# Graph-attention kernel on Trainium2: edge rows laid out by tile once on VectorE, Q-row stores issued ahead of the feature loads, and a gather ring of 20 slots for 16

**Profiler page.** How to read it: one execution, slowest core, us unless ns; L and a number is a source line. 1 busy time by engine, 2 the same in 40 slices (tenths; PEclk the granted TensorE clock), 3 DMA queues, 4 the chain that set the end, 5 groups by cost and what they waited for, 6 DMA issues and landing times.

```text
span 2901.9 us, 38997 instructions
## 1 busy us (share of the span) xinstructions
PE 1783.7 (61%) x10344; PEld 1498.6 (52%) x10345; DVE 1484.3 (51%) x3784; ACT 1374.0 (47%) x3293; POOL 1582.9 (55%) x1628
## 2 busy tenths in 40 slices
PE   6166755665665656665665656566566666666666
PEld 5055644554554545555554555555554555555555
DVE  4154445554554555555555555555455554545557
ACT  4154544444454444444444444444444544444445
POOL 2645555555555555555555555555555555555550
PEclk9577677777777777777777777777777777767777
DMA  8345444444444444444444444444444444444441
GB/s 246 114 118 168 126 120 121 123 123 120 120 126 121 120 119 122 124 121 118 120 126 121 122 122 121 122 122 126 121 117 120 127 122 120 125 120 121 122 117 37
DMA packets 281901, 358.35 MB, mean 123 GB/s; under 512 B 144624, under 2 KB 177599, under 8 KB 281682
## 3 DMA queue, kind: packets, MB, share of 16 engines
q0 software_dynamic: 77376, 211.39, 24.6%
q1 hardware_dynamic: 203730, 144.18, 18.8%
q10 hardware_dynamic: 576, 0.26, 0.0%
HBM read 339.69 MB, written 15.97 MB: 123 GB/s over the span
## 4 chain that ended last, share of the span: by engine, by line
PE 60%; issue 35%; another core or an unknown queue 2%; DVE 1%; DMA 1%; ACT 1%; DVEq 0%; ACTq 0%; SPq 0%
PE psW L626 22%; PE psE L606 19%; PE psT L590 9%; PE psF L598 6%; PE psQ L616 3%; PE psE L553 1%; DMA near_table<-kv 0%; DVE acc L935 0%; DMA w_e<-in_L_gnn_WE_dram 0%; ACT kv L709 0%; ACT q_stage L730 0%; DMA q_table<-q_stage 0%; ACT kv L708 0%; ACT q_stage L724 0%
## 5 line engine op out<-in xcount | busy, mean ns | idle before, releaser
L492 POOL DMA_INDIRECT kv<-kv_table,src_idx x1612 | 1579.3, 980 | 1206.5 <-DVE msg L986 743.4
L626 PE MATMUL psW<-msg,hot 128*128 128x136 f32 x3224 | 677.5, 373 | 1009.0 <-issue 1006.2
L626 PEld LDWEIGHTS psW<-msg,hot 128*128 128x128 f32 x3224 | 588.0, 265 | 1042.4 <-issue 1040.6
L1002 DVE TENSOR_TENSOR acc<-psW,acc 64x136 f32 x806 | 239.4, 297 | 1032.7 <-remote 831.1
L763 ACT ACTIVATE attrT<-psT 128x512 f32<-128x512 f32 x403 | 240.3, 596 | 835.8 <-remote 812.6
L606 PE MATMUL psE<-w_e,attrT 128*128 128x128 f32 x3224 | 574.7, 332 | 0.3 <-DVE prod L965 0.3
L606 PEld LDWEIGHTS psE<-w_e,attrT 128*128 128x128 f32 x3224 | 491.8, 234 | 131.0 <-issue 131.0
L752 ACT ACTIVATE hot<-iota,local 128x128 f32<-128x128 f32 x1612 | 508.8, 386 | 0.0
L965 DVE TENSOR_TENSOR prod<-kv,psE 128x512 f32<-128x512 f32 x403 | 275.2, 683 | 244.5 <-issue 202.4
L775 ACT ACTIVATE msg<-clipped 128x32 f32<-128x32 f32 x403 | 92.4, 229 | 557.9 <-DVE clipped L981 419.1
L590 PE MATMUL psT<-ident,attr 128*128 128x128 f32 x1612 | 341.5, 352 | 9.0 <-ACT attrT L763 9.0
(11 more groups left out here) (103 smaller groups left out, 373.7 us busy)
## 6 DMA issues: line engine op xcount, KB each, us to landing
attr<-in_edge_attr_dram SPq DMA_DIRECT2D x403, 256.0 KB
kv<-kv_table,src_idx POOLq DMA_INDIRECT x1612
q_near<-q_table SPq DMA_DIRECT2D x403, 32.0 KB
kv_table<-kv_stage SPq DMA_DIRECT2D x12, 512.0 KB, 3.8
q_table<-q_stage SPq DMA_DIRECT2D x12, 384.0 KB
hot<-in_x_dram SPq DMA_DIRECT2D x12, 256.0 KB, 4.2
xT<-in_x_dram SPq DMA_DIRECT2D x8, 384.0 KB
out_dram<-xT SPq DMA_DIRECT2D x45, 64.0 KB
```

The lines of the kernel that those rows point to most:

```text
L492: nc.gpsimd.indirect_dma_start(out=kv[:, g % RINGS, t, :], out_offset=None, in_=kv_table, in_offset=bass.IndirectOffsetOnAxis(ap=src_idx[: ...
L626: last = nc.tensor.matmul(psW[:, g % 2, 0:MW], hot[:, g % HOTS, t, :], msg[:, g % MSGS, t, :], start=(t == 0), stop=(t == TILES - 1))
```

**Old kernel.**

| what | value |
|---|---|
| median of three runs | 2911.94 us |
| the profiled execution, its span | 2903.65 us, 2901.9 us |
| busy: TensorE, weight loads, VectorE, ScalarE, GpSimd | 1783.7, 1498.6, 1484.3, 1374.0, 1582.9 us |
| mean granted TensorE clock | 0.738 |
| first gather starts | 51.21 us |
| 64th gather (the ring of 16 is full) starts | 130.83 us |
| last store of Q rows is issued | 144.34 us |
| first score product (VectorE, line 965) starts | 158.03 us |

**Reference program.**

```python
Qh, Kh, Vh = (h @ WQ), (h @ WK), (h @ WV)        # each reshaped to (N, 8, 16)
Eh = (edge_attr @ WE).reshape(-1, 8, 16)
score = einsum('ehd,ehd,ehd->eh', Kh[src], Qh[dst], Eh) / 4
score = exp(clip(score, -5.0, 5.0))
wV = segment_sum(Vh[src] * score[:, :, None], dst)
Z = segment_sum(score, dst)
out = layernorm(x + (wV / (Z[:, :, None] + 1e-6)).reshape(N, 128))
```

**Patch.** The permutation of edges from partition order into tile order, which ScalarE made in both feature activations and TensorE by strided reads in the turn of the local places, is made by VectorE when it first reads the destinations. The repeated edges are masked with a constant row and a maximum on VectorE. SyncE issues the stores of Q rows right after the near_table store: the three small stores of the places come after the third Q chunk, the loads of features after the eighth. K and V weights count on a semaphore of their own, the first indices come early, the turned places go through other PSUM banks, and the ring has 20 slots, of which seven hold scratch rows and four serve as K and V staging during the prologue.

```diff
@@ -14,7 +14,7 @@
 TURN = 8
-RINGS = 16
+RINGS = 20
 NEAR = 42
...
@@ -108,7 +108,6 @@
         kv = sb("kv", [P, RINGS, TILES, 2 * dim])
-        kv_stage = sb("kv_stage", [P, KV_STAGES, CW, 2 * dim])
         q_stage = sb("q_stage", [P, Q_STAGES, CW, PARTS, dim], BF16)
...
@@ -155,20 +154,25 @@
         rows = acc[:, :, :].rearrange("p w m -> p (w m)")
-        local_rows = rows[:, 0:GC * GROUP].rearrange("p (c e) -> p c e", c=GC)
         dst_rows = rows[:, 0:GC * GROUP].bitcast(I32).rearrange("p (c e) -> p c e", c=GC)
...
         main = rows[:, 2 * GC * GROUP:3 * GC * GROUP].rearrange("p (c e) -> p c e", c=GC)
-        spare = kv[:, RINGS - 5:RINGS, :, :].rearrange("p s t d -> p (s t d)")
+        repeated = msg[:, 0, :, :].rearrange("p t m -> p (t m)")[:, 0:GROUP]
+        SPARE = 7
+        kv_stage = kv[:, RINGS - SPARE - KV_STAGES:RINGS - SPARE, :, :]
+        spare = kv[:, RINGS - SPARE:RINGS, :, :].rearrange("p s t d -> p (s t d)")
         square = spare[:, 0:GC * GROUP].rearrange("p (c e) -> p c e", c=GC)
-        feat_rows = spare[:, GC * GROUP:GC * GROUP * 5 // 2].bitcast(BF16).rearrange("p (c f e) -> p c f e", c=GC, f=3)
+        local_rows = spare[:, GC * GROUP:2 * GC * GROUP].rearrange("p (c e) -> p c e", c=GC)
+        place_ints = spare[:, GC * GROUP:2 * GC * GROUP].bitcast(I32).rearrange("p (c e) -> p c e", c=GC)
+        feat_rows = spare[:, 2 * GC * GROUP:GC * GROUP * 7 // 2].bitcast(BF16)\
+            .rearrange("p (c f e) -> p c f e", c=GC, f=3)
         psT = pb("psT", [P, GROUP])
...
         psX = [psT, psF]
-        turn_bank = [psQ[:, 0, :], psQ[:, 1, :], psT[:, :], psF[:, :]]
+        turn_bank = [psQ[:, 0, :], psQ[:, 1, :], psW[:, 0, :], psW[:, 1, :]]
...
@@ -309,7 +316,10 @@
-            for c in range(XBUFS):
+            load_x(0)
+            sp.dma_start(src_idx[:, 0:2, :], src[0:2 * GROUP].rearrange("(u p t) -> p u t", u=2, p=P).bitcast(U32))\
+                .then_inc(idx_first, 16)
+            for c in range(1, XBUFS):
                 load_x(c)
...
@@ -332,22 +342,26 @@
                         .then_inc(kv_stored[c % KV_STAGES], 16)
-                if c == CH - 4:
-                    for b in range(3):
+                if c == 0:
+                    load_indices(0)
+                elif c == CH - 4:
+                    for b in range(1, 3):
                         load_indices(b)
...
             sp.dma_start(near_table.rearrange("(c p) f e -> p c f e", p=P), feat_rows).then_inc(near_stored, 16)
-            sp.wait_ge(places_ok, 1)
-            for row in range(3):
-                sp.dma_start(table[0:1, row, COLUMN[row]:COLUMN[row] + G], place_rows[row:row + 1, :])\
-                    .then_inc(places_in, 16)
-            sp.wait_ge(near_stored, 16)
-            for k in range(2):
-                load_feats(k)
             for c in range(CH):
+                if c == 3:
+                    sp.wait_ge(places_ok, 1)
+                    for row in range(3):
+                        sp.dma_start(table[0:1, row, COLUMN[row]:COLUMN[row] + G], place_rows[row:row + 1, :])\
+                            .then_inc(places_in, 16)
+                elif c == 8:
+                    sp.wait_ge(near_stored, 16)
+                    for k in range(2):
+                        load_feats(k)
                 w0, n = c * CW, chunk_windows(c)
...
@@ -473,29 +487,37 @@
-            pool.wait_ge(prep, 8)
-            last = local_rows[:, GC - 1, :]
-            nc.gpsimd.affine_select(out=last, in_=last, compare_op=ALU.is_ge, fill=REPEATED_EDGE,
-                                    base=LAST_ROW * 2 * GROUP - REPEATED, pattern=[[1, GROUP]],
-                                    channel_multiplier=-2 * GROUP).then_inc(masked, 1)
+            nc.gpsimd.memset(repeated, 0.0).then_inc(repeated_set, 1)
+            pool.wait_ge(repeated_set, 1)
+            nc.gpsimd.affine_select(out=repeated.rearrange("p (t q) -> p t q", t=TILES),
+                                    in_=repeated.rearrange("p (t q) -> p t q", t=TILES), compare_op=ALU.is_ge,
+                                    fill=REPEATED_EDGE, base=LAST_ROW * 2 * GROUP - REPEATED,
+                                    pattern=[[1, TILES], [TILES, P]], channel_multiplier=-2 * GROUP)\
+                .then_inc(repeated_ok, 1)
             def gather(g):
-                if g % TURN == 0:
+                if g == 0:
+                    pool.wait_ge(idx_first, 16)
+                elif g == 2:
+                    pool.wait_ge(idx_in[0], 16)
+                elif g % TURN == 0:
                     pool.wait_ge(idx_in[g // TURN % 4], (g // TURN // 4 + 1) * 16)
+                if g == 0:
+                    for i in range(KV_STAGES):
+                        pool.wait_ge(kv_stored[i], 16 * len(range(i, CH, KV_STAGES)))
                 if g == G - 1:
...
                     pool.wait_ge(msg_ok, g - RINGS + 1)
-                if g == RINGS - 5:
+                if g == RINGS - SPARE:
                     pool.wait_ge(near_stored, 16)
+                    pool.wait_ge(unturned, 1)
                 for t in range(TILES):
...
-            for i in range(KV_STAGES):
-                pool.wait_ge(kv_stored[i], 16 * len(range(i, CH, KV_STAGES)))
             for g in range(G):
...
@@ -524,34 +546,41 @@
-                pe.wait_ge(masked, 1)
-                pe.wait_ge(xT_ok, CH)
+                pe.wait_ge(prep, 9)
                 for t in range(TILES):
                     for c in range(GC):
-                        edges = local_rows[:, c, :].rearrange("g (p t) -> g t p", t=TILES)[:, t, :]
-                        last = nc.tensor.transpose(turn_bank[t][:, c * P:(c + 1) * P], edges, ident[:, :])
+                        last = nc.tensor.transpose(turn_bank[t][:, c * P:(c + 1) * P],
+                                                   local_rows[:, c, t * P:(t + 1) * P], ident[:, :])
                 last.then_inc(turned, 1)
...
-                pe.wait_ge(prep, 11)
+                pe.wait_ge(prep, 12)
                 for c in range(GC):
-                    last = nc.tensor.matmul(psW[0:3, 0, c * P:(c + 1) * P], place_cols[:, c, :], ident[:, :],
+                    last = nc.tensor.matmul(psQ[0:3, 0, c * P:(c + 1) * P], place_cols[:, c, :], ident[:, :],
                                             start=True, stop=True)
                 last.then_inc(turned, 1)
...
@@ -674,14 +701,16 @@
         def _(act):
-            weights = ((w_kv[:, 0:dim], wk), (w_kv[:, dim:2 * dim], wv), (w_q[:, :], wq), (w_e[:, :], we))
-            for to, weight in weights:
+            for to, weight in ((w_kv[:, 0:dim], wk), (w_kv[:, dim:2 * dim], wv)):
+                act.dma_start(to, weight).then_inc(w_kv_in, 16)
+            for to, weight in ((w_q[:, :], wq), (w_e[:, :], we)):
                 act.dma_start(to, weight).then_inc(w_in, 16)
...
@@ -693,21 +722,15 @@
...
                     act.wait_ge(near_ok, 1)
-                nc.scalar.activation(in_tiles(feat_rows[:, c, 0, :]), by_tile(near[:, c, :]), ACT.Copy, bias=-1.0)
-                nc.scalar.activation(in_tiles(square[:, c, :]), by_tile(near[:, c, :]), ACT.Square,
-                                     bias=minus_one[:, 0:1]).then_inc(squared, 1)
+                nc.scalar.activation(feat_rows[:, c, 0, :], near[:, c, :], ACT.Copy, bias=-1.0)
+                nc.scalar.activation(square[:, c, :], near[:, c, :], ACT.Square, bias=minus_one[:, 0:1])\
+                    .then_inc(squared, 1)
...
@@ -734,10 +757,10 @@
                     copy_kv(c - 1)
-                if CH - 8 <= c < CH - 4:
-                    near_features(c - (CH - 8))
-                elif c >= CH - 4:
-                    square_high(c - (CH - 4))
+                if 6 <= c < 6 + GC:
+                    near_features(c - 6)
+                if 7 <= c < 7 + GC:
+                    square_high(c - 7)
             copy_turned()
...
@@ -857,8 +887,8 @@
                 for c in range(GC):
-                    last = nc.vector.tensor_scalar(near[:, c, :], dst_rows[:, c, :], base_col[:, c:c + 1], None,
-                                                   ALU.subtract)
+                    last = nc.vector.tensor_scalar(in_tiles(near[:, c, :]), by_tile(dst_rows[:, c, :]),
+                                                   base_col[:, c:c + 1], None, ALU.subtract)
                 last.then_inc(prep, 1)
...
@@ -875,21 +905,28 @@
                 if half == 0:
-                    nc.vector.tensor_scalar(dst_rows, dst_rows, P - 1, None, ALU.bitwise_and).then_inc(prep, 1)
+                    for c in range(GC):
+                        last = nc.vector.tensor_scalar(in_tiles(place_ints[:, c, :]), by_tile(dst_rows[:, c, :]), P - 1,
+                                                       None, ALU.bitwise_and)
+                    last.then_inc(prep, 1)
                 else:
                     dve.wait_ge(prep, 6)
-                    nc.vector.tensor_scalar(local_rows, dst_rows, 1.0, None, ALU.add).then_inc(prep, 1)
```

(85 more changed lines are left out.)

**Outcome.** The kernel now needs 0.62% more time.

The changed kernel takes 2930.59 us, the median of 11 runs (2926.71 to 2936.95), beside 2911.94 us for the kernel before in its own 11 runs (2904.58 to 2925.66). The ratio is 1.0062, 95% interval 1.0046 to 1.0079. The profiled execution took 2917.39 us with a span of 2915.6 us, 13.7 us over the span before; both profiled executions (2917.39 and 2903.65 us) were shorter than every one of the 11 timed runs of their kernel, and the medians lie 18.65 us apart. Ratios are those recorded for each comparison; the quotient of two medians can differ from them by up to 0.2%.

What follows compares the result with a forecast made beforehand. The prediction took the loop as not limited by the ring, since GpSimd waits for VectorE to free slots, and the change as acting at both ends: 2911.9 + 5 - 12 = about 2905 us; predicted 2904, range 2880 to 2918.

Steps and rivals of the forecast that it cites:

- The Q stores are held up by the gathers: Start: ScalarE's waits for Q stores, up to 21.3 us, 69.3 in all, were read as caused by GpSimd's gathers.
- The start costs 5 us, the delay of the first scores: Start: with 80 gathers ahead, the first scores were put at about 163 us, 5 later than before.
- The gain that was set against the gathers: Start, against 17 us of delay: 4 to 5 us in K and V chunks, Q stores 8 to 10 us earlier.
- The tail gives back 11 to 12 us: End: four more groups run without gathers, about 4.0 us each against 6.8 to 6.9, saving 11 to 12 us.
- More slots give no faster period: Loop over groups: slots are full nearly always, so the period stays about 6.8 us a group; no term in the sum.
- The other side: Q stores held up until the 80th gather, half the tail gain: +17 - 6, about 2923 us; slower had 0.19.

**Why the prediction was wrong.**

The cause of the slowdown is the ring of 20. With the ring alone put back to 16 the kernel took 2904.94 us, 0.9975 of the kernel before, while the changed kernel came out at 1.0062, 1.0054 and 1.0052 of it in three comparisons. The rest of the change is a small gain. In the two profiled executions that are compared the changed kernel is 13.7 us longer: 17.0 up to VectorE's 31st score product, 10.2 in the next 350 groups, and 13.5 given back behind them. Two steps of the prediction failed: its price for the start (5 us) and its reason that more slots leave the loop's period as it is (0 us).

- **The Q stores are held up by the gathers: right.** With no gather made before all Q rows were stored, the last Q store was issued at 78.14 us and not at 142.08, and the longest wait for a Q store in that stretch was 4.9 us where it had been 21.3. It isn't the DMA's bandwidth: in the changed kernel the DMA moved 119 to 125 GB/s at a 0.41 to 0.42 share from 80 to 140 us, while ScalarE waited, and 287 GB/s at 0.87 from 40 to 60 us. The Trainium skill, DMA: Bandwidth & Descriptors, section SWDGE vs HWDGE vs iDMA, says that transfers issued by GpSimd and by SyncE feed different queues inside each DMA engine, served in turn; a DMA share of 0.42 agrees with there being room for both.
- **The start costs 5 us, the delay of the first scores: this step failed.** The first score came at 162.8 us, 4.8 later, as forecast (with luck: two further profiles had 156.3 and 149.1 us), but it isn't the end of the start. The first groups run beside the stalls and the next gathers, and the 31st score came 17.0 us later than before, in the further profiles 11.0 and 8.4. The term was sized at the wrong event: 5 us stood where 8 to 17 were measured. The gain that was set against the gathers was small: the Q stores began 7.3 us earlier (48.07 us for 55.35, forecast 8 to 10), the last was issued 2.3 us earlier.
- **The tail gives back 11 to 12 us: right.** Four groups at 6.861 us are 27.4 us, and the stretch behind the last gather grew by 15.0 (83.7 to 98.7): 12.4 us. (The forecast took about 4.0 us a group without gathers; each of the four added 15.0 / 4 = 3.75.) Counted from the 381st score it is 13.5, in the further profiles 13.8 and 14.5.
- **"More slots give no faster period", and the sum took it as unchanged: this step failed too.** It wasn't faster, it was slower. Between the 31st and the 381st score the three profiles of the changed kernel took 10.2, 13.1 and 12.8 us more than the kernel before; the ring of 16 took 0.1 less, and 20 slots with at most 16 groups gathered ahead 2.2 more. The timed runs show that the whole slowdown hangs on the ring's depth; how much of it comes through this stretch, and how, isn't shown, as said below.
- **The other side was put at 2923 us** by 80 gathers that delay the scores by 17 and a tail that gives back half. The 17 us came, by the 31st score if not at the first; the tail gave back all that was forecast and not half; the time was worse, 2930.6 us, and in the profiles it is the middle that neither sum had.

So the start's 17.0 and the tail's 13.5 nearly cancel in the compared profiles, where the sum had 5 and 12; in the two further profiles the start was smaller, and the two ends together gained 2.8 and 6.1 us. What the extra gathers cost in all can be said in timed runs. Beside the changed kernel at 2921.4 us on one chip, GpSimd held at group 16 until all Q rows were stored gave 2911.63, and 20 slots with at most 16 groups gathered ahead 2909.81: 10 and 12 us less. Where the held kernel saves them isn't shown: it makes its 16 further gathers right behind the Q stage, and in its two profiles the 31st score comes 15.4 and 17.2 us later than in the kernel before, no sooner than in the changed kernel. A second part stays open: with the same 16 groups ahead, 20 slots took 1.0024 of the kernel before (1.0004 to 1.0044) and 16 slots 0.9975 (0.996 to 0.9989), on two chips. Why the buffer of 20 would cost that wasn't found.

Nor was it shown what lengthens the middle. It doesn't follow the depth alone: a ring of 12 took 11.2 us more there than the kernel before, and the ring of 20 with the old order of SyncE's stores 0.1 less. Two profiles of one kernel, a ring of 20 with GpSimd held at group 16, took 21.5 and 0.5 us more. Each of these is one execution, so of the middle only this is measured, that it was long in all three profiles of the changed kernel.

That gathering ahead isn't free is shown, if not by what path. When 92 gathers ran in a row beside the loop, VectorE waited 32.8 and 33.1 us at a time and only four groups' products started between 93 and 185 us. A group costs 6.86 us with its gathers and, as an estimate, (98.7 - 83.7) / 4 = 3.75 us without: moving its four gathers (5.0 us) to the prologue saves 3.1 us at the end and takes up to 5.0 from a start that is on the path (8.4 to 17.0 us for four groups in three profiles, 2.1 to 4.3 each). A ring of 12 shows the same from the other side: its start was 19.3 us shorter than that of the kernel before and its tail 10.4 longer; with a middle 11.2 longer its time was 0.9988 of it (0.9968 to 1.0009), no difference that was measured.

**What to carry over.**

Where the trace shows that one engine's burst holds the others, prefetching deeper doesn't hide its work but moves it; count it as an exchange between the stage it goes to and the stage it leaves, each at its own marginal price. A ring that is always full is no reason to call its depth harmless: measure depth alone before it is bundled with other edits, since here it turned a gain of 0.25% into a loss of 0.5 to 0.6%. Price a start where the loop has reached its period, not at its first event: here the first score showed 4.8 us of 17.0. And before the middle of one trace is read as a cause, take a second trace of the same kernel; here two differed by 21 us over 350 groups.

**What was not expected of the hardware.**

- While GpSimd made gathers back to back (92 in a row, one each 1.25 us), the other engines nearly stood still. VectorE waited up to 33.1 us for a signal of another engine, and TensorE spaced matmuls of 0.27 us by up to 2.5 us of idle time, and ScalarE waited 63.8 us once, while the DMA share was 0.39 to 0.41 and moved 111 GB/s. The Trainium skill, SBUF — State Buffer, section Who interferes with whom, states that only VectorE and GpSimd contend for SBUF ports and that TensorE and ScalarE wait for nobody there. TensorE and ScalarE stood still here as well, so contention for those ports doesn't by itself account for what these traces show, unless they only waited for others; the cause wasn't found.
- The length of one stall doesn't follow the number of gathers in a row. ScalarE's longest wait in the Q stage was 21.4, 21.4 and 21.3 us in the changed kernel with 12, 16 and 20 slots (48, 64 and 80 gathers); within the 92 gathers VectorE's were 12.5, 32.8 and 33.1 us, and 32.1 and 32.0 us before the first score in two profiles of the changed kernel. What more gathers move is the end of the start: with 12, 16 and 20 slots the 31st score came at 329.1, 348.9 and 365.4 us, and the last Q store was issued at 125.6, 143.7 and 142.1.
- Profiled executions of one kernel differ in the middle of the loop as much as kernels do: a ring of 20 with GpSimd held at group 16 had spans of 2927.3 and 2906.3 us in two, and all of that lies between its 31st and 381st scores (21.0 us). The granted clock over that stretch was 0.74 in both.
